# Second attention of a graph and transformer kernel: four staging buffers for queries and keys, head 0 loaded between the stores, the value bias moved behind the output weights

## The edit

- The second attention gets four staging pairs instead of two, so chunks n=2 and n=3 no longer wait for a store.
- SyncE stores n=0 and n=1, waits for them, loads head 0, and only then stores n=2 and n=3 and loads heads 1 and 2.
- The values are evicted by ScalarE without their bias. ScalarE spreads bv over 128 columns, TensorE multiplies that by Wo, and VectorE adds the product to bo once.
- From value tile 4 on, two blocks of head 0's maxima follow each value tile on TensorE; the last 8 of the 32 blocks come after the last tile.

```diff
--- before
+++ after
@@ -173,7 +173,8 @@
         gwo = at(16, [P, 4, D], F32)
-        bias_v, bias_o = (at(16 + i, [P, D], F32) for i in range(2))
+        bias_o = at(17, [P, D], F32)
+        bv_square = at(186, [P, KC, P], F32)
         fwq, fwk, fwv, fwo = (at(20 + 2 * i, [P, KC, D], F32) for i in range(4))
@@ -328,6 +329,15 @@
         bk_cols = sb("bk_cols", [P, 2], F32)
+        bv_cols = sb("bv_cols", [P, 2], F32)
+        G.sets, F.sets = 2, 2 * F.chunks
+        G.staged = [(hi_st[:, n % 2, :], lo_st[:, n % 2, :]) for n in range(2 * G.chunks)]
+        F.staged = [(hi_st[:, n, :], lo_st[:, n, :]) for n in range(2)] + \
+            [(at(92 + 4 * n, [P, N], F16), at(100 + 4 * n, [P, N], F16)) for n in range(2)]
+        F.s.qk_stored += [sem(f"ffn_qk_stored{n}") for n in (2, 3)]
+        F.s.bias = sem("ffn_output_bias")
@@ -451,10 +461,11 @@
                 dst, c, per = (A.d.q, A.d.k)[n % 2], n // 2, P // A.dim
-                for part, src in ((n % 2, hi_st), (1 - n % 2, lo_st)):
+                high, low = A.staged[n]
+                for part, src in ((n % 2, high), (1 - n % 2, low)):
                     for h in range(per):
-                        sp.dma_start(dst[c * per + h, part, :, :], src[h * A.dim:(h + 1) * A.dim, n % 2, :])\
-                            .then_inc(A.s.qk_stored[n % 2], 16)
+                        sp.dma_start(dst[c * per + h, part, :, :], src[h * A.dim:(h + 1) * A.dim, :])\
+                            .then_inc(A.s.qk_stored[n % A.sets], 16)
@@ -489,6 +500,7 @@
             sp.dma_start(bk_cols[:, :], fW["bk"].rearrange("(c p) -> p c", p=P), allow_slow_non_contiguous=True).then_inc(s_fw, 16)
+            sp.dma_start(bv_cols[:, :], fW["bv"].rearrange("(c p) -> p c", p=P), allow_slow_non_contiguous=True).then_inc(s_fw, 16)
@@ -587,10 +599,10 @@
-                for i in range(2):
-                    sp.wait_ge(F.s.qk_stored[i], F.store_step * F.chunks)
-                for h in range(3):
+                for h in range(1, 3):
                     load_keys(F, h, h)
+                for n in range(2, 2 * F.chunks):
+                    sp.wait_ge(F.s.qk_stored[n], F.store_step)
@@ -651,13 +663,17 @@
             sp.wait_ge(G.s.proj_used, T)
-            for dst, src in ((bias_v, fW["bv"]), (bias_o, fW["bo"])):
-                sp.dma_start(dst, src.partition_broadcast(P)).then_inc(s_fw, 16)
+            sp.dma_start(bias_o, fW["bo"].partition_broadcast(P)).then_inc(s_fw, 16)
             for i, src in enumerate((fW["ln1_g"], fW["ln1_b"])):
...
             sp.dma_start(rows_d[:, 0:D].rearrange("(t p) d -> p t d", p=P), xs).then_inc(s_x1, 16)
-            for n in range(2 * F.chunks):
+            for n in range(2):
+                store_chunk(F, D_GNN, n)
+            for n in range(2):
+                sp.wait_ge(F.s.qk_stored[n], F.store_step)
+            load_keys(F, 0, 0)
+            for n in range(2, 2 * F.chunks):
                 store_chunk(F, D_GNN, n)
@@ -805,7 +821,7 @@
                     pool.wait_ge(F.s.nx, T)
-                    pool.wait_ge(s_fw, 16 * 7)
+                    pool.wait_ge(F.s.bias, 3)
                 pool.tensor_scalar(xs[:, t, :], xs[:, t, :], mv[:, t, 0:1], rstd[:, t:t + 1], ALU.subtract, ALU.mult)\
@@ -817,6 +833,9 @@
                     base_of(s // 8)
+                if s == 4:
+                    for n in range(2, 2 * F.chunks):
+                        pool.wait_ge(F.s.qk_stored[n], F.store_step)
                 if s % 8 == 4 and s // 8 < W // 2:
@@ -892,13 +911,13 @@
                 n, b, j = k // NB, k % NB, d_base + k
-                if n >= 2 and b == 0:
+                if A is G and n >= 2 and b == 0:
                     act.wait_ge(A.s.qk_stored[n % 2], A.store_step * (n // 2))
-                    if A is G and n == 2:
+                    if n == 2:
                         act.wait_ge(A.s.loaded[0], 16 * A.first_loads)
...
                 act.wait_ge(s_mmD, j + 1)
-                bank, dst = ps[:, A.bank + j % A.banks, :], hi_st[:, n % 2, b * BLOCK:(b + 1) * BLOCK]
+                bank, dst = ps[:, A.bank + j % A.banks, :], A.staged[n][0][:, b * BLOCK:(b + 1) * BLOCK]
                 if A is F:
@@ -1018,10 +1037,16 @@
             ones_row(2)
+            for c in range(KC):
+                nc.scalar.activation(bv_square[:, c, :], ones[:, :], ACT.Copy, scale=bv_cols[:, c:c + 1])\
+                    .then_inc(F.s.bias, 1)
             for k in range(FD_QK):
                 high_half(F, D_GNN, k)
-            for i in range(2):
-                act.wait_ge(F.s.qk_stored[i], F.store_step * F.chunks)
+            for t in range(T):
+                act.wait_ge(F.s.v_full, t + 1)
+                nc.scalar.activation(F.v[:, t, :], ps[:, 4 + t % 2, 0:D], ACT.Copy).then_inc(F.s.v_out, 1)
+            for n in range(2):
+                act.wait_ge(F.s.qk_stored[n], F.store_step)
             ones_row(1)
@@ -1188,9 +1213,16 @@
+                pe.wait_ge(F.s.bias, KC)
+                for c in range(KC):
+                    m = pe.matmul(ps[:, 0, 0:D], bv_square[:, c, :], fwo[:, c, :], start=c == 0, stop=c == KC - 1)
+                m.then_inc(F.s.proj, 1)
                 for t in range(T):
                     project_values(F, t)
-                for u in range(T * NB // 2):
+                    if t >= 4:
+                        for u in range(2 * (t - 4), 2 * (t - 3)):
+                            max_block(0, u)
+                for u in range(2 * (T - 4), T * NB // 2):
                     max_block(0, u)
@@ -1623,15 +1655,15 @@
                 n, b, j = k // NB, k % NB, d_base + k
-                if n >= 2 and b == 0:
+                if A is G and n >= 2 and b == 0:
                     dve.wait_ge(A.s.qk_stored[n % 2], A.store_step * (n // 2))
-                    if A is G and n == 2:
+                    if n == 2:
                         dve.wait_ge(A.s.loaded[0], 16 * A.first_loads)
...
                 cols = slice(b * BLOCK, (b + 1) * BLOCK)
-                bank, hi, lo = ps[:, A.bank + j % A.banks, :], hi_st[:, n % 2, cols], lo_st[:, n % 2, cols]
+                bank, hi, lo = ps[:, A.bank + j % A.banks, :], A.staged[n][0][:, cols], A.staged[n][1][:, cols]
                 if A is F:
@@ -1766,9 +1798,8 @@
-                for t in range(T):
-                    dve.wait_ge(F.s.v_full, t + 1)
-                    nc.vector.tensor_tensor(F.v[:, t, :], ps[:, 4 + t % 2, 0:D], bias_v, ALU.add).then_inc(F.s.v_out, 1)
+                dve.wait_ge(F.s.proj, 1)
+                nc.vector.tensor_tensor(bias_o, ps[:, 0, 0:D], bias_o, ALU.add).then_inc(F.s.bias, 1)
                 for u in range(T * NB // 2):
@@ -1818,7 +1849,7 @@
             def residual(t):
-                dve.wait_ge(F.s.proj, t + 1)
+                dve.wait_ge(F.s.proj, t + 2)
                 nc.vector.tensor_tensor(ts[:, t, :], ps[:, t % 4, 0:D], xs[:, t, :], ALU.add).then_inc(F.s.proj_used, 1)
...
                 return ts[:, t, :]
```

## The computation

```python
q = (x @ Wq + bq).reshape(b, s, H, HD)
k = (x @ Wk + bk).reshape(b, s, H, HD)
v = (x @ Wv + bv).reshape(b, s, H, HD)
scores = jnp.einsum('bqhd,bkhd->bhqk', q, k) / jnp.sqrt(jnp.float32(HD))
attn = jax.nn.softmax(scores, axis=-1)
o = jnp.einsum('bhqk,bkhd->bqhd', attn, v).reshape(b, s, d) @ Wo + bo
h = _layernorm(x + o, ln1_g, ln1_b)
```

## Where the time went without the edit

| What | Before |
|---|---|
| time, median of 3 | 1589.6 us |
| the profiled execution: its time | 1588.89 us |
| the profiled execution: its span | 1587.2 us |
| granted TensorE clock, mean | 0.949 |
| TensorE busy | 1413.1 us (89%) |
| VectorE busy | 1059.1 us (67%) |
| ScalarE busy | 960.4 us (61%) |
| GpSimd busy | 1033.5 us (65%) |

### Profiler output for the unedited kernel

How to read it: one execution, slowest core, us unless ns; L and a number is a source line. 1 busy time by engine, 2 the same in 40 slices (tenths; PEclk the granted TensorE clock), 3 DMA queues, 4 the chain that set the end, 5 groups by cost and what they waited for, 6 DMA issues and landing times.

```text
span 1587.2 us, 33212 instructions
## 1 busy us (share of the span) xinstructions
PE 1413.1 (89%) x12719; PEld 657.2 (41%) x12719; DVE 1059.1 (67%) x2255; ACT 960.4 (61%) x1157; POOL 1033.5 (65%) x558
## 2 busy tenths in 40 slices
PE   3788799999999999999976799999999987469996
PEld 1333344444444444432543133333333323457775
DVE  6477576767677676751466878888888815756564
ACT  1344688888888888889232156666666674312322
POOL 3000488888878888889457358888888797723331
PEclk9899999999999999999977699999999999569999
DMA  6787302020202111111067101112110026611100
GB/s 132 179 183 183 93 8 61 9 61 8 61 19 49 34 35 41 28 39 62 7 189 236 41 9 35 39 32 42 29 35 16 9 55 117 196 57 53 47 26 6
DMA packets 72298, 101.48 MB, mean 64 GB/s; under 512 B 33868, under 2 KB 50061, under 8 KB 71440
## 3 DMA queue, kind: packets, MB, share of 16 engines
q1 hardware_dynamic: 49456, 58.97, 14.1%
q0 software_dynamic: 18304, 35.67, 10.2%
q10 hardware_dynamic: 4384, 4.72, 0.9%
HBM read 82.62 MB, written 28.76 MB: 70 GB/s over the span
## 4 chain that ended last, share of the span: by engine, by line
PE 74%; DVE 11%; POOL 6%; issue 3%; DMA 3%; ACT 2%; SPq 1%; DVEq 0%; POOLq 0%; ACTq 0%
PE ps L1224 19%; PE ps L1323 12%; PE ps L1128 12%; PE ps L1172 6%; DVE amax L1754 4%; POOL arena L745 4%; PE ps L1186 3%; PE ps L1407 2%; PE ps L1517 2%; PE ps L1509 2%; POOL arena L796 2%; PE ps L1511 2%; PE ps L1510 1%; PE ps L1519 1%; PE ps L1106 1%
## 5 line engine op out<-in xcount | busy, mean ns | idle before, releaser
L745 POOL TENSOR_TENSOR arena<-arena 128x1024 f32<-128x1024 f32 x208 | 491.8, 2364 | 127.9 <-ACT arena L982 101.4
L1224 PE MATMUL ps<-arena 128*64 128x512 f16 (+1 forms) x3072 | 388.0, 383 | 21.1 <-DVE amax L1648 15.7
L1648 DVE CUSTOM_DVE_ANT_0 arena<-ps,arena 128x512 bf16<-128x512 f32 x512 | 341.1, 691 | 86.7 <-PE ps L1224 84.8
L1754 DVE TENSOR_REDUCE amax<-ps 128x1 f32<-128x512 f32 x512 | 334.8, 689 | 74.5 <-PE ps L1128 71.5
L930 ACT ACTIVATE arena<-ps 128x1024 f32<-128x1024 f32 x256 | 261.3, 1024 | 190.0 <-PE ps L1128 184.7
L796 POOL TENSOR_TENSOR arena<-arena 128x1024 f32<-128x1024 f32 x128 | 302.0, 2375 | 100.3 <-ACT arena L930 95.1
L1128 PE MATMUL ps<-arena 96*32 96x512 f16 (+1 forms) x4096 | 298.6, 395 | 25.7 <-DVE amax L1754 11.1
L1224 PEld LDWEIGHTS ps<-arena 128*64 128x64 f16 (+1 forms) x3072 | 172.0, 109 | 311.7 <-issue 129.6
L982 ACT ACTIVATE arena<-ps 128x1024 f32<-128x1024 f32 x256 | 261.0, 1020 | 64.2 <-PE ps L1224 57.6
L960 ACT ACTIVATE ps<-arena 128x1024 f32<-128x1024 uint8 x258 | 265.1, 1028 | 10.8 <-PE ps L1274 2.6
L1323 PE MATMUL ps<-arena 128*64 128x512 f32 x1024 | 265.2, 597 | 4.3 <-ACT arena L982 4.1
(11 more groups left out here) (178 smaller groups left out, 1586.7 us busy)
## 6 DMA issues: line engine op xcount, KB each, us to landing
arena<-in_L_ffn_W POOLq DMA_DIRECT2D x32, 512.0 KB, 4.8
arena<-in_adj POOLq DMA_DIRECT2D x16, 512.0 KB, 8.4
arena<-gnn_q SPq DMA_DIRECT2D x21, 256.0 KB, 4.7
gnn_q<-arena SPq DMA_DIRECT2D x16, 256.0 KB, 4.9
gnn_k<-arena SPq DMA_DIRECT2D x16, 256.0 KB, 5.7
gnn_v<-arena ACTq DMA_DIRECT2D x16, 256.0 KB, 5.4
arena<-gnn_v SPq DMA_DIRECT2D x8, 512.0 KB, 6.0
arena<-in_L_ffn_W POOLq DMA_DIRECT2D x16, 256.0 KB, 5.4
```

Of the source, the lines that this page charges most:

```text
L745: pool.tensor_tensor(total, first, A.p[:, n % RING, :], ALU.add).then_inc(A.s.summed, 1)
L1224: m = pe.matmul(bank[c:c + A.dim, :], weights[:, c:c + A.dim], moving, start=start, stop=stop, skip_group_check=onto)
L1648: nc.vector.tensor_tensor_reduce(out=A.junk[:, u % 2, :], in0=bank, in1=mask_rows[:, qt, mb * BLOCK:(mb + 1) * BLOCK], scale=1.0, scalar=- ...
L1754: nc.vector.tensor_reduce(amax[:, u // NB, u % NB:u % NB + 1], ps[:, 6 + job % 2, :], AX.X, ALU.max)\
```

## A guess before measuring

The prediction took a chain through the staging buffers, not an engine, as the bound. From 1589.6 us it took off 13.0 for earlier maxima and added 1.5 for the mixed stretch: 1578 us, range 1571 to 1586.

## Timing with the edit

New time over old: 0.9962, so close to no change.

| What | Before | After |
|---|---|---|
| time, median of 6 runs each | 1588.57 us | 1581.55 us |
| lowest and highest | 1586.1 to 1591.2 | 1579.09 to 1583.86 |
| ratio | | 0.9962, 95% interval 0.9947 to 0.9978 |
| the profiled execution: its time | 1588.89 us | 1583.86 us |
| the profiled execution: its span | 1587.2 us | 1582.1 us |

The kernel is 7.0 us (0.4%) faster by the medians. The profiled execution after is the slowest of its six, so the two spans differ by 5.1 us only.

The account below looks back on a forecast made before the run.

Parts of the forecast that it names:

- The change removes the second pair's staging and stores from this chain.: Before head 0's maxima: its load may start about 838.8, take 7.8 us, and maxima start about 846.6, 13.0 us earlier.
- the chain one through the staging buffers: Where the change acts: n=1's store must land (838.65) before the fourth chunk is staged; no engine is the bound.
- the sharing with the stores: Slower case: head 0's load shares queues with 16 stores and expert weights, takes 7 us longer; slower had chance 0.03.
- Neither adds to the chain: Before the maxima: offset squares fit beside the projection, ScalarE evicts values in idle time; neither lengthens the chain.
- Loss of 1 to 2 us in the mixed stretch.: Value tiles between the first 24 blocks of maxima: mostly full TensorE clock expected, costing 1 to 2 us.
- The rival with 0.50 through the mixed stretch (+9 us): Value tiles among maxima blocks: half clock throughout costs 9 us; with a longer load about 1593 us; slower, chance 0.03.
- The steps after the maxima keep their length.: Steps following head 0's maxima: their length is unchanged, so they add no term to the sum.

## Review

### Why the prediction was right, and where its sum was off

The prediction was 1578 us (range 1571 to 1586), faster. Measured are 1581.55 us: the direction and the range held, and 7.0 us were gained of the 11.6 forecast. That forecast was counted from 1589.6 us, the kernel before in three runs; in six it is 1588.57 us.

**The main cause.** The kernel is faster because SyncE loads the first head of the second attention as soon as the first two chunks of queries and keys are stored, ahead of the stores of the other two. The load starts at 839.88 instead of 851.84, and the first block of row maxima at 849.72 instead of 859.64, 9.9 us earlier. With SyncE's old order put back and all else kept, the kernel took 1589.6 us (ratio to the kernel before 1.0012, 0.9997 to 1.0026): the whole gain gone. With two staging buffers put back and the new order kept, it took 1580.3 us (0.9955, 0.9938 to 0.9973): nothing lost. So the first named part of the change, four buffers, isn't what helps.

**"The change removes the second pair's staging and stores from this chain."** Right in where the load would start: behind the last store of the first two chunks. But the prediction called the chain one through the staging buffers. With two buffers put back the load began at 839.90, as with four (839.88), so it was SyncE's order that had to change and not the number of buffers. The size was put at 13.0 us and measured 9.9 us, for two reasons. The load was assumed to take the 7.8 us of before and took 9.8, and it began 1.1 us later than forecast. With the stores held until the load had landed, it took 6.6 us and the kernel 1577.3 us, with an interval (0.9914 to 0.9951) that overlaps the changed kernel's. Yet with two staging buffers the load's last transfer took 4.6 us with the stores directly behind it, against 8.1 us in the changed kernel. So the traces show that this transfer varies by up to 3.5 us. They don't show that the stores behind it are the cause, and this stays open. The prediction had named the sharing with the stores as a way to lose time, but gave it no term in the sum.

**"Neither adds to the chain": the cost of the value offset.** Its own work, two ScalarE copies in 0.69 us and a product of 1.13 us on TensorE, is small as forecast. But removing the 128 KB load of the value bias moved GpSimd's first cast of expert weights onto VectorE's normalisation. A pair of tiles takes VectorE 0.73 us alone and 3.02, 3.58 and 3.56 us beside GpSimd (1.45, 2.00 and 3.25 us before), and the first store was issued 26.1 us after the normalisation began, against 22.65 before. With that unused load put back the stretch was 22.6 us and the kernel took 1575.6 us (ratio 0.9925, 0.9907 to 0.9943; the changed kernel 0.9962, 0.9947 to 0.9978). That gain of 5.9 us is more than the stretch explains, and the rest isn't tied to the load. In all six kernels made without that load the fourth pair lost, but the fourth to sixth together took 7.4 to 10.2 us against 6.7 with it: a loss of 0.7 to 3.5 us, with the changed kernel's trace at the upper end. The section "SBUF: two separate sides" of SBUF — State Buffer in the Trainium skill says that GpSimd and VectorE, in those of VectorE's instructions that need it, take a shared pair of ports as an exclusive lock, and whichever starts first keeps it for the whole instruction. The trace agrees in the times: VectorE's pair begun at 808.62 ends at 812.20, right behind GpSimd's subtraction, which ends at 812.05.

**Loss of 1 to 2 us in the mixed stretch.** Too pessimistic. VectorE's pace there is 0.72 us a block against 0.70, and the 32 blocks in sum took 22.2 us against 22.55. The clock stayed at 1.00, where mostly full clock was forecast. The rival with 0.50 through the mixed stretch (+9 us) did not come about. With the load put last, where TensorE idled 11.88 us ahead of the first block, the clock was at 0.50 for about the first 5 us of the stretch, and the 32 blocks took 23.9 us.

**"The steps after the maxima keep their length."** This step failed. The first six exponentials spread over 39.2 us instead of 35.8, so 3.5 us were given back. The granted clock over these steps was 0.51 (1.2 GHz nearly throughout) against 0.68 before. With each of the first head's last 40 blocks made twice, the clock was at 1.00 for most of the later steps, and these took 21.3 us against 25.0 us. The step from the third to the fourth exponential fits this in all eight kernels: 10.6 us at a clock of 0.50 (three kernels), 9.9 at 0.67 (two), 8.7 at 0.81, 8.5 at 0.91, and 8.9 at 1.00 with the doubled blocks. So the clock sets the length of such a step down to about 8.4 us, its 12 blocks at VectorE's pace. The runs don't show why the clock rose at some points before and hardly at all after. TensorE: Matmul & The Clock Gate in the Trainium skill ("What's actually happening") says that half speed is the resting state and activity lifts it; the doubled blocks agree, as the clock reached 1.00 with them between 890 and 905, where without them it stayed at 0.50.

The sum in rows: 9.9 us at the first block, 0.5 us won in the blocks, 3.5 us lost in the first steps makes 7.0 us at the sixth exponential (922.57 and 915.60). Another 1.6 us go until the last exponential and 0.3 us behind it. These two were not tested. The clock is at 1.00 in nearly all of the stretch up to the last exponential in both traces, and runs of one kernel differ by 5 us among themselves.

What stays open is the value of the mixing alone. Without it the kernel took 1582.9 us, 1.3 us more, with overlapping intervals: the first block came 4.2 us later and the sixth exponential 3.3 us later. The value evictions on ScalarE were not run alone either; with SyncE's old order they, the mixing and the four buffers together gained nothing.

### What to carry to other kernels

When a buffer wait and a transfer order lie on one chain, find out which transfer the consumer really needs. Here moving one load ahead of the stores of two chunks carried the gain, and the buffers that seemed to be the obstacle added nothing that can be measured. When such a load is moved, don't count on its old length: here it took 9.8 us where it had taken 7.8. Holding back what is queued behind it is worth a try (6.6 us in the kernel that did), though these runs don't settle that this is what shortened it. Count a removed transfer as a change of timing too, and look at which engines it lets start earlier.

### What the runs showed of the hardware

- A transfer of 256 KB on SyncE's queue landed in 4.6 to 8.1 us in five kernels that issued stores of 128 KB directly behind it, and in 4.8 us in the one that held them back, all with GpSimd's transfers of expert weights running.
- A shift of GpSimd's start by about 0.6 us against VectorE (0.24 us behind a pair of normalised tiles, or 0.36 us ahead of it) changed that pair from 1.45 to 3.02 us. From that pair to the second one behind it the loss was 0.7 to 3.5 us over the six kernels with the earlier start.
- With 32 blocks at VectorE's pace of 0.70 us each and no value tiles between, TensorE's clock was at 1.00 up to 859 and at 0.50 from there on (the kernel without mixing, first block at 853.94). With a value tile before every two blocks it kept 2.4 GHz. In the kernel that loads head 0 last, which came into that stretch at 1.2 GHz, it was back at 2.4 GHz about 5 us later. In the third to fifth step, which depend on TensorE too, the 1.2 GHz level took 25.0 us where mostly 2.4 GHz took 21.3 us.
